# Transposed q/k projection in fp32r, and attention with maxima and scores on the two halves of TensorE's rows

**Trace summary.** The page is one execution under the profiler, slowest core; times in us unless marked ns, Lnnn a source line. Parts: engine busy times, 40 slices in busy tenths (PEclk is TensorE's granted clock), DMA queues, the critical chain, the costliest instruction groups (busy, mean ns, idle before and its releaser), DMA issues. The chain is left out here.

```text
span 1423.9 us, 23822 instructions
## 1 busy us (share of the span) xinstructions
PE 1120.6 (79%) x7206; PEld 696.1 (49%) x7206; DVE 848.4 (60%) x1768; ACT 686.5 (48%) x1070; POOL 356.2 (25%) x542
## 2 busy tenths in 40 slices
PE   3887999999973789879999999635629999899940
PEld 2666333333321457653333333224529888888830
DVE  2454977777702577878777776035733656565636
ACT  3454065566561346642655655513314666566611
POOL 1020021111110343201111112114631344354423
PEclk9877599999996888876999999856759999999975
DMA  3000000000004200000000000033123677677644
GB/s 107 1 1 0 2 9 10 9 9 9 13 9 126 64 25 1 1 1 1 10 11 10 9 9 10 11 105 79 34 82 134 218 245 231 221 237 235 209 152 158
DMA packets 60180, 99.95 MB, mean 70 GB/s; under 512 B 18572, under 2 KB 36364, under 8 KB 56662
## 3 DMA queue, kind: packets, MB, share of 16 engines
q1 hardware_dynamic: 50774, 77.10, 17.5%
q0 software_dynamic: 9344, 22.07, 4.7%
HBM read 81.26 MB, written 22.71 MB: 73 GB/s over the span
## 5 line engine op out<-in xcount | busy, mean ns | idle before, releaser
L1001 DVE TENSOR_REDUCE b_mraw<-b_psU 128x1 f32<-128x512 f32 (+3 forms) x768 | 384.1, 551 | 115.3 <-PE b_psU L1027 69.2
L982 ACT ACTIVATE b_pt<-b_psE 128x1024 f32<-128x1024 f32 (+1 forms) x384 | 295.8, 813 | 211.8 <-PE b_psE L1044 210.3
L1024 PE MATMUL b_psU<-k,q 96*128 (+4 forms) x768 | 249.1, 361 | 14.5 <-PEq L56 3.6
L1044 PE MATMUL b_psE<-q,k 99*128 (+4 forms) x768 | 189.8, 334 | 23.0 <-ACT b_pt L982 17.5
L1064 PE MATMUL b_psO<-b_pt,b_vg 128*32 128x512 f32 (+3 forms) x1536 | 164.2, 515 | 15.0 <-ACT b_ob L972 11.0
L1024 PEld LDWEIGHTS b_psU<-k,q 96*128 (+1 forms) x768 | 76.7, 100 | 196.3 <-DVE b_mraw L1001 83.7
L1498 PE MATMUL m_psG<-m_x_hi,m_gu_hi 128*128 128x256 f32 x416 | 121.0, 291 | 0.0
L926 POOL TENSOR_SCALAR_AFFINE_SELECT b_pt<-b_pt 128x512 f32<-128x512 f32 (+1 forms) x96 | 74.4, 792 | 180.3 <-ACT b_pt L982 180.2
L1044 PEld LDWEIGHTS b_psE<-q,k 99*128 (+1 forms) x768 | 66.0, 99 | 108.3 <-ACT b_pt L982 43.1
L1498 PE MATMUL m_psG<-m_x_lo,m_gu_hi 128*128 128x256 f32 x416 | 118.9, 286 | 0.0
L1498 PE MATMUL m_psG<-m_x_hi,m_gu_lo 128*128 128x256 f32 x416 | 118.9, 286 | 0.0
(11 more groups left out here) (268 smaller groups left out, 2002.0 us busy)
## 6 DMA issues: line engine op xcount, KB each, us to landing
m_raw_gu<-in_gu SPq DMA_DIRECT2D x27, 1024.0 KB, 4.9
m_raw_dn<-in_dn SPq DMA_DIRECT2D x27, 512.0 KB, 4.2
ctx_scratch<-b_ob SPq DMA_DIRECT2D x128, 32.0 KB
c_inv<-rden_scratch SPq DMA_DIRECT2D x64, 64.0 KB
c_ctx_raw<-ctx_scratch SPq DMA_DIRECT2D x16, 256.0 KB, 3.8
x<-in_x SPq DMA_DIRECT2D x8, 256.0 KB, 4.6
den_scratch<-b_ob SPq DMA_DIRECT2D x128, 2.0 KB
c_w_raw<-in_wd SPq DMA_DIRECT2D x8, 256.0 KB, 3.3
```

The lines of the kernel that those rows point to most:

```text
L982: nc.scalar.activation(pt[n % P_BUFS][:, j, 0:width], psE[u % 2][:, 0:width], ACT.Exp, scale=scale).then_inc(s_p, 1)
L1001: nc.vector.tensor_reduce(mraw[:, (u // len(UNITS)) * NB + qb, slot:slot + 1], psU[u % U_BUFS][:, 0:nk], AX.X, ALU.max).then_inc(s_max, 1)
L1024: last = nc.tensor.matmul(out[:, 0:nk], head(gm, j, qb * P, P), keys(gm, k0, nk), start=True, stop=not diagonal)
L1044: last = nc.tensor.matmul(psE[u % 2][:, col:col + w], keys(g, kb * P, P, STACK + MROWS), head(g, j, q0, w, STACK + MROWS), start=True, sto ...
```

**Timings so far.**

| what | value |
|---|---|
| timed executions | 1421.37, 1423.95, 1427.02 us; median 1423.95 us |
| span of the profiled execution | 1423.9 us, 23,822 instructions (the page gives no other time for it) |
| TensorE busy | 1120.6 us (79%), 7,206 matmuls |
| VectorE busy | 848.4 us (60%) |
| ScalarE busy | 686.5 us (48%) |
| GpSimd busy | 356.2 us (25%) |
| bytes moved by DMA | 99.95 MB |

**Computes.**

```python
# attention 0 (attention 1 has no bias, another rope base, interleaved rope pairs, a causal mask of the same extent)
qkv = einsum('bsh,oh->bso', x, w_qkv) + b_qkv          # 32 query heads, 8 key/value heads, head size 16
q, k = rope(q), rope(k)
k, v = repeat(k, 4), repeat(v, 4)
scores = einsum('bqhd,bkhd->bhqk', q, k) * scale       # 1024 x 1024 for each head, causal
probs = softmax(where(mask, scores, min))
ctx = einsum('bhqk,bkhd->bqhd', probs, v)
out = ctx @ w_dense.T
```

**Change tried.** The projection now gives q and k transposed: for 256 tokens at a time, each of six chunks of 128 weight columns is the stationary side and the tokens are the moving side; a seventh chunk gives v as before, with tokens on partitions. Rope works on these rows with tables of 128 x 1024 (VectorE multiplies, GpSimd adds). The result is split into two fp32r parts and stored to DRAM. Attention loads, for each group, q and k stacks of 48 rows (three slots of 16: high and high, high and low, low and high) twice: to partitions 0 to 47 for the units of the maxima, and to partitions 64 to 111 for the scores, with the three maximum rows behind them. Both loads run up to three groups ahead. The causal mask of a unit is added by two matmuls of 64 rows in the low half. Units are handed out in an order that alternates wide and narrow ones. Each step's value products stand behind the next step's four scores, and a unit may stand behind each single score tile. The loops over groups are written out.

```diff
-A_HOPS = ["a_rstd", "a_apply", "a_turn", "a_high", "a_low", "a_project", "a_project2", "a_rope", "s_high", "s_rest", "s_middle",
-          "s_rest2", "s_low", "s_turn01", "s_take01", "s_turn23", "s_take23", "s_take_k"]
+A_HOPS = ["a_rstd", "a_apply", "a_turn", "a_high", "a_low", "p_q0a", "p_q0b", "p_q1a", "p_q1b", "p_ka", "p_kb", "p_va",
+          "p_vb", "r_hi", "r_lo"]
...
-            loads += [(cos[:], io[f"cos{before}"]), (sin[:], io[f"sin{before}"])]
-            loads += [(bq[:], io["bq"])] if before == 0 else []
+            loads += [(cos[:], io[f"cos{before}"]), (sin[:], io[f"sin{before}"]), (sink[:], io[f"sink{before}"])]
+            loads += [(bqk[:], io["bqk"]), (bv[:], io["bv"])] if bias else []
...
+            def keep(m):
...
+                sp.wait_ge(s_rlo, m + 1)
+                for part, piece in ((0, r_hi[m % 2]), (1, r_lo[m % 2])):
+                    if u < 2:
+                        sp.dma_start(io["q_parts"][part, u, :, :, at].rearrange("f p t -> p f t"),
+                                     piece[:].bitcast(F32)).then_inc(s_keep[m % 2], 16)
+                    else:
+                        sp.dma_start(io["k_parts"][part, :, at], piece[:, 0, :].bitcast(F32)).then_inc(s_keep[m % 2], 16)
...
+            def parts_of(i, u, half):
+                if i % 2 == 0:
+                    return
...
+                for k in range(KC):
+                    for j, (wt, a) in enumerate(((wq_hi, hi), (wq_hi, lo), (wq_lo, hi))):
+                        last = nc.tensor.matmul(psQ[m % 2][:, half, :], wt[:, k, at], a[:, k, :],
+                                                start=(k == 0 and j == 0), stop=(k == KC - 1 and j == 2))
...
+        q = [b.sb(f"q{n}", [P, REP, S], F32R) for n in range(Q_BUFS)]
+        k = [b.sb(f"k{n}", [P, S], F32R) for n in range(Q_BUFS)]
...
+                both = q_part(0).unsqueeze(0).to_broadcast([2, HD, REP, S])
+                sp.dma_start(into_q[base:base + 2 * HD].bitcast(F32), both).then_inc(signal, 16)
+                sp.dma_start(into_q[base + 2 * HD:base + 3 * HD].bitcast(F32), q_part(1)).then_inc(signal, 16)
+                for slot, part in enumerate((0, 1, 0)):
+                    sp.dma_start(into_k[base + slot * HD:base + (slot + 1) * HD].bitcast(F32), k_part(part)
+                                 ).then_inc(signal, 16)
...
-                last = nc.tensor.matmul(out[:, 0:nk], head(gm, j, qb * P, P), keys(gm, k0, nk), start=True,
-                                        stop=not diagonal)
+                last = nc.tensor.matmul(out[:, 0:nk], q[g % Q_BUFS][LOW:LOW + STACK, j, qb * P:(qb + 1) * P],
+                                        k[g % Q_BUFS][LOW:LOW + STACK, k0:k0 + nk], start=True, stop=not diagonal)
                 if diagonal:
-                    last = nc.tensor.matmul(out[:, nk - P:nk], identb[:], mask[:], start=False, stop=True)
+                    for h in range(2):
+                        last = nc.tensor.matmul(out[:, nk - P + h * QH:nk], pick[:, h, :], mask[:, h, h * QH:P],
+                                                start=False, stop=h == 1)
...
+                rows = slice(HIGH, HIGH + STACK + MROWS)
+                last = nc.tensor.matmul(psE[u % 2][:, col:col + w], k[g % Q_BUFS][rows, kb * P:(kb + 1) * P],
+                                        q[g % Q_BUFS][rows, j, q0:q0 + w], start=True, stop=True)
...
-                    work = [lambda n=n, j=j: scores(g, n, j) for j in range(REP)]
+                    def scores(j, units):
+                        for t in range(len(STEPS[n][1])):
+                            score(g, n, j, t)
+                            for u in units[0:1]:
+                                unit(gm, u)
+                            units = units[1:]
+                        for u in units:
+                            unit(gm, u)
...
-                        if n - 1 in DIAG:
-                            work += tiles
-                        else:
-                            work = work[0:2] + tiles[0:1] + work[2:3] + tiles[1:2] + work[3:4] + tiles[2:]
+                        work += tiles
```

More of the change, by code:

```diff
@@ L27 @@
 QK_HEADS = NH + NKV
-SLOTS = 6
-STACK = SLOTS * HD
+HALF = HD // 2
+STACK = 3 * HD
 MROWS = 3
 VW = 32
+QUART = 2 * P
+CHUNKS = 7
+WCOLS = CHUNKS * P
 E0, TOP0 = 64, 8
@@ L181, in row_phase @@
[L181 to L192, removed]
+            bias = before == 0
+            bqk, bv = (b.sb("bqk", [P, CHUNKS - 1]), b.sb("bv", [P, P])) if bias else (None, None)
@@ L236, in row_phase, with ropes, adds @@
         split_slot = [-1] * n_first + [(3 + 4 * k if after is not None else k) for k in range(len(splits) - n_first)]
-        assert before is None or max(split_slot) + 1 < plan.slot("a_project", 0)
+        assert before is None or max(split_slot) + 1 < plan.slot("p_q0a", 1)
         def sums_after(stage, i):
             return sums.index((stage, i)) + 1
+        def ropes(m):
+            if before != 0:
+                return 2 * m
+            return 10 * (m // 3) + 4 * (m % 3)
+        def adds(m):
+            return 5 * (m // 3) + 2 * (m % 3)
         block = ctx.enter_context(nc.Block())
@@ L272, in _ @@
                     weights(n)
+                for m in range(3 * NB // 2):
+                    keep(m)
+                kept()
             else:
@@ L302, in _ @@
                         normalised(i - 4)
+                if before is not None:
+                    for m in range(3 * NB // 2):
+                        keep(m)
+                    kept()
                 if moe is not None:
@@ L404, in take @@
[L404 to L407, removed]
+                q, at = i // 2, slice((i % 2) * P, (i % 2 + 1) * P)
+                if i % 2 == 0 and q >= 2:
+                    act.wait_ge(s_vp, 2 * (q - 1))
+                nc.scalar.copy(n_hi[q % 2][:, :, at], psT[:]).then_inc(s_n_hi, 1)
@@ new lines, in rope_high, with take_v @@
+            def rope_high(i, u):
+                if i % 2 == 0:
+                    return
+                m = 3 * (i // 2) + u
+                width = 2 if u < 2 else 1
+                act.wait_ge(s_turned, adds(m + 1))
+                if m >= 2:
+                    act.wait_ge(s_keep[m % 2], 32 * (m // 2))
+                nc.scalar.copy(r_hi[m % 2][:, 0:width, :], turned[m % 2][:, 0:width, :]).then_inc(s_rhi, 1)
+            def take_v(i):
+                if i % 2 == 0:
+                    return
+                act.wait_ge(s_vp, i + 1)
+                nc.scalar.copy(attn["v"][:, i - 1:i + 1, :, 0:HD],
+                               psV[:].rearrange("p b (g d) -> p b g d", d=HD)).then_inc(s_v, 1)
@@ L409, in m_take, with rope_high_v @@
+            def rope_high_v(i):
+                rope_high(i, 2)
+                if not bias:
+                    take_v(i)
             def m_take(i):
@@ L465, in m_scatter, with rope_add @@
                                                  rows_of[:, TOP1 * i + k, :], None).then_inc(moe["s_scattered"], 16)
+            def rope_add(i, u):
+                if i % 2 == 0:
+                    return
+                m = 3 * (i // 2) + u
+                pool.wait_ge(s_rope, ropes(m + 1))
+                if m >= 2:
+                    pool.wait_ge(s_rlo, m - 1)
+                c, s_, out = t_cos[m % 2], t_sin[m % 2], turned[m % 2]
+                if u < 2:
+                    nc.gpsimd.tensor_tensor(out[:, 0, :], c[:, 0, :], s_[:, 1, :], ALU.subtract).then_inc(s_turned, 1)
+                    nc.gpsimd.tensor_tensor(out[:, 1, :], c[:, 1, :], s_[:, 0, :], ALU.add).then_inc(s_turned, 1)
+                else:
+                    nc.gpsimd.tensor_tensor(out[:, 0, :], c[:, 0, :], s_[:, 0, :], ALU.add).then_inc(s_turned, 1)
             parts = {f"{k}_rstd": (lambda i, k=k: rstd(k, i)) for k in kinds}
+            if before is not None:
+                parts.update(p_q1b=lambda i: rope_add(i, 0), p_kb=lambda i: rope_add(i, 1), p_vb=lambda i: rope_add(i, 2))
             plan.run(dict(parts, m_scatter=m_scatter), oldest_first=False)
[L470 to L474, removed]
         @block.vector
@@ L562, in a_low @@
             def a_low(i):
+                q, at = i // 2, slice((i % 2) * P, (i % 2 + 1) * P)
                 dve.wait_ge(s_n_hi, i + 1)
[L564 to L600, removed]
-                else:
-                    dst, src = attn["k"][0:STACK, :, i * P:(i + 1) * P], psK[0:STACK, :, :]
-                nc.vector.tensor_copy(dst, src).then_inc(s_ste_dve, 1)
+                if i % 2 == 0 and q >= 2:
+                    dve.wait_ge(s_vp, 2 * (q - 1))
@@ new lines, in a_low, with rope @@
+                nc.vector.tensor_tensor(n_lo[q % 2][:, :, at], psT[:], n_hi[q % 2][:, :, at].bitcast(F32),
+                                        ALU.subtract).then_inc(s_n_lo, 1)
+            def rope(i, u):
+                if i % 2 == 0:
+                    return
+                quarter = i // 2
+                m = 3 * quarter + u
```

(160 more changed lines are left out.)

342 lines of the change are left out of this document (139 added, 203 removed).

**Effect.** The edit cost 17.3% of the run time.

The changed kernel takes 1688.05 us (median of four, 1663.58 to 1696.50) against 1422.68 us: slower, ratio 1.173 (95% interval 1.166 to 1.181). The profiled execution has a span of 1693.1 us.

The account below looks back on a forecast made before the run. No engine was taken as full in steady attention: TensorE's products run serially, ScalarE and VectorE waiting in turn. 1424 - 84 (attention) - 53 (row phases) + 36 (tables, memory trip, first load) = 1323 us, 8 in 10 between 1255 and 1405.

Parts of the forecast that it names:

- the overlap of maxima and scores on two halves of the rows: Steady attention: neighbours overlap, up to 8.6 us leave TensorE's serial time; a group 27.5 us, from 32.6.
- the fp32r type: Attention products: fp32r in place of bf16, about 0.47 ns a column, should cost little.
- The rival: Attention: halves do not overlap, clock 0.76 in place of 0.94, about 56 us twice, near 1520 us; slower 0.12.
- The start of the attention: Tables, q and k through memory, first replicated load before any maximum: about 18 us a layer.
- The row phases: The two row phases, 118 and 145 us, lose bf16 stacks, transposes and copies: 33 and 20 us off.
- the 36: Added cost in both layers of tables, q and k through memory and the first replicated load: 36 us.

Follow-up runs that it names:

- the wide rows with the whole mask: Changed kernel with units and scores contracting over both copies (rows 0 to 95 and 0 to 98, doubled scores) and the mask as one 128-row product: 1545.03 us.

**Why the prediction was wrong.**

- **The main cause is the clock of TensorE in the attention.** The prediction let the overlap of maxima and scores on two halves of the rows take up to 8.6 us of columns off TensorE's serial time, and so forecast 27.5 us a group. That the clock of the steady stretch, 1.00, would hold for products of half the rows it took for granted, and this is the step that failed. A group took 46.6 us, against 32.9 before. The overlap came (unit and score start together), but with 48 to 51 rows in each product the granted clock was 0.60 in a steady window in which TensorE showed 97% busy, and 0.57 over the attention, near the lower of its two levels, 0.50. Before, it was 1.00 in the steady stretch, the upper level, and 0.92 over the attention. A run of eight value products of 512 columns, the same in form in both kernels, took 1.07 us at the upper level and 1.93 us at the lower. In the steady parts of both attentions each of 13 rises of the clock stands behind a stretch of mostly value products, which use 128 rows, and each of 13 falls behind one of narrow products alone. Of the 352 us that the two attentions took more, about 172 lie in their twelve steady groups, 160 in the two starts and 20 in the ends. With contraction over 96 and 99 rows (by a second copy, which doubles the scores) and the mask in one piece, the clock was 0.98, a group took 36.9 us, and the kernel 1545 us in place of 1688. With all products in one half, without overlap, the clock stayed at 0.57 and the kernel took 1852 us; with the old order of the value products, 1663 us. So, of what was tried, the lower clock of the steady groups goes with the products on 48 to 64 rows, not with the order (0.57 with the old one), the fp32r type (0.98 on wide rows), the loads (0.60 from 200 to 400 us with the split ones) or the overlap. With wide rows but the mask still on 64 rows the clock rose in stretches only, and the kernel took 1701 us; whether the rows of the mask or the pauses around it do that isn't shown.
- **The rival named this clock, but tied it to a condition that failed.** It said that "the halves do not overlap and the emptier TensorE runs at the row phase's mean clock, 0.76": they did overlap, TensorE was not empty, and the clock fell further, to 0.57. Like the forecast, it read the clock from how full TensorE is; 97% busy stood beside 0.60 in the changed kernel and 94% beside 1.00 before.
- **The overlap is worth less than the columns say.** Two products of 512 columns one behind the other took 0.43 us before (two scores, from 189.26 to 189.69 us). Beside each other at the upper clock, the score was followed after 0.34 us, but the unit only after 0.42 us; at the lower clock both after 0.59 us. In a single half, at the lower clock, a product of 512 columns was followed after 0.43 us, so that without overlap a group took 59 us, some 12 us more. The surplus of 0.1 to 0.2 us over the columns stands in alternating halves (0.59 us) and not in a single one (0.43 us for 512 columns). What it is, no run shows: that a weight load comes to light there, as the theory of the wide rows with the whole mask has it, was the author's reading.
- **The start of the attention was mis-sized.** The prediction set 18 us a layer for tables, the trip through memory and the first load, an estimate with no measurement behind it. From the phase's start to the second group's maxima it is 80 us more than before: TensorE waits 70.7 us a layer for DMA, since stacks arrive at 63 GB/s and the small transfer of the maximum rows queues behind two prefetched groups. With the loads split so that none has an outermost axis of two, the waits of both layers together fell from 141 to 63 us and the kernel to 1607 us. The busy share of the 16 engines while the stacks came in was 0.22 before the split and 0.93 after it; the bytes per second rose 1.8 times only, from 63 to 114 GB/s. That the outermost axis of two was what held them back fits this, but the split also made nine transfers a stack of five, and no run tells the two apart.
- **The row phases were right in direction and undervalued.** Predicted -53 us, less a part of the 36; measured -84 us net of the tables (141.7 to 87.7 us and 197.5 to 167.8 us). The transposed projection is a gain that the attention gives back four times over (352 us).
- **What stays open:** with the wide rows, the mask in one piece and the split loads together the kernel takes 1457.5 us, 32 us over the 1425.55 us that the kernel before took beside it (ratio 1.023), and it leaves out the halving of its doubled scores. Its two attentions hold 116 us more: about 70 in the two starts, where the units now need both copies and TensorE waits 54.1 us for the stacks (49.1 us to the first maxima of a layer against 24.1, 40.9 to the next against 30.8), and 24 in each layer's steady groups of 36.9 us. How much of those is the change between bf16 and fp32r was read from the timeline (0.08 us a mask), not tested. Why the granted clock goes with the rows of the products is open as well: the runs show only that it did (0.57 to 0.60 with units and scores on 48 to 51 rows, 0.98 to 1.00 with them on 96 to 99 and the mask on 128).

**What to carry to other kernels.**

Halving the rows of a product so that two can run beside each other pays only if the clock holds (here a group took 46.6 us at a mean clock of 0.60, and 32.9 us at 1.00 before): look at the granted clock of the stretch, not at the busy share, and test it with the same program on full rows. Count also what each change of the rows in use, or of type, adds between neighbours (about 0.1 us on the way into a mask pair, 0.08 us between a bf16 mask and an fp32r product here). Where a phase starts by reading back what the last one wrote, look at what stands in the queue ahead of the first byte that matters (40.8 us a layer for 48 KB here): try the same bytes in transfers cut otherwise (81 us here), and issue the small, needed one ahead of the prefetch (not tried here).

**What the runs showed of the hardware.**

- The granted clock of TensorE was low though it was nearly always busy: 0.60 at 97% busy and 0.57 at 99% with 48 to 51 rows, 0.98 at 94% with 96 to 99 rows, 0.69 to 0.98 in stretches with wide rows and a mask on 64. In the changed kernel it rose behind stretches of products on 128 rows and fell behind stretches of products on 48 to 64.
- Between neighbours on different parts of the rows a score of 512 columns was followed 0.1 us later at the upper clock (0.34 us) than a product of 512 columns between fp32r products on the same rows (0.24 us), and the unit beside it 0.2 us later (0.42 us). Behind a bf16 mask on 128 rows an fp32r product of 512 columns was followed 0.08 us later (0.32 us).
- The split of the loads raised the busy share of the DMA engines 4.2 times (0.22 to 0.93), the bytes per second 1.8 times (63 to 114 GB/s), for rows of 4 KB.
